# Moving GpSimd's reciprocal root for the input between two scatters of the preceding step

**Profiler page.** One profiled execution on the slowest core, in us unless ns is written; L12 is line 12 of the kernel. 1 busy time (PEld: TensorE's weight loads), 2 busy tenths in 40 slices (PEclk: granted clock), 3 DMA queues, 4 the chain that ended last, 5 costly groups with the idle time before them and its releaser, 6 DMA issues.

```text
span 539.6 us, 16107 instructions
## 1 busy us (share of the span) xinstructions
PE 408.6 (76%) x5587; PEld 318.6 (59%) x5587; DVE 341.9 (63%) x1062; ACT 263.8 (49%) x587; POOL 331.8 (61%) x282
## 2 busy tenths in 40 slices
PE   3463598888999999898988727799997988886100
PEld 2242476666777777676777613588886867665000
DVE  4785377888888788987877540477865545733200
ACT  1110355444665456565556520688896685764000
POOL 7442033377777777677765885038658786686683
PEclk9996799999999999999999968799999898989555
DMA  9997787588887887888895345346555454343331
GB/s 185 228 219 168 197 219 179 156 175 189 190 195 174 182 172 176 176 194 156 175 186 91 47 36 98 119 101 122 89 95 99 92 79 81 29 35 30 29 34 16
DMA packets 89045, 70.31 MB, mean 130 GB/s; under 512 B 8992, under 2 KB 75808, under 8 KB 88480
## 3 DMA queue, kind: packets, MB, share of 16 engines
q1 hardware_dynamic: 68208, 60.09, 43.8%
q0 software_dynamic: 20784, 9.53, 19.4%
HBM read 38.85 MB, written 30.74 MB: 129 GB/s over the span
## 4 chain that ended last, share of the span: by engine, by line
POOL 24%; issue 10%; PE 8%; DMA 8%; DVE 1%; SPq 1%; ACT 1%; POOLq 0%; DVEq 0%; ACTq 0%
POOL out L1421 16%; PE bank L470 7%; DMA out<-ys,row_token 6%; POOL queues L1332 5%; POOL base L1366 1%; PE bank L694 1%; DMA xs<-queues 1%; DMA queues<-rows,index 1%; SPq L354 0%; POOL parts L1395 0%; POOL rest L1392 0%; DMA q_pack<-maxT 0%; DVE ys L1229 0%; PE bank L725 0%; DVE xTp L1179 0%
## 5 line engine op out<-in xcount | busy, mean ns | idle before, releaser
L1421 POOL DMA_INDIRECT out<-ys,row_token x80 | 125.7, 1571 | 71.2 <-issue 47.9
L1332 POOL DMA_INDIRECT queues<-rows,index x64 | 100.0, 1562 | 19.2 <-issue 19.0
L918 DVE TENSOR_REDUCE maxima<-bank 128x4 f32<-128x512 f32 x128 | 87.2, 684 | 33.4 <-PE bank L470 31.6
L781 ACT ACTIVATE probs<-bank 128x512 f32<-128x512 f32 x128 | 76.4, 597 | 51.9 <-PE bank L470 51.2
L470 PE MATMUL bank<-xTp,w1p 128*128 128x512 f32 (+1 forms) x288 | 68.4, 391 | 10.2 <-DVE xTp L1179 10.2
L470 PE MATMUL bank<-k_pack,q_pack 128*64 128x128 bf16 x1024 | 54.4, 231 | 19.5 <-DMA k_pack<-k_scratch 17.7
L470 PEld LDWEIGHTS bank<-xTp,w1p 128*128 128x128 f32 x288 | 51.8, 207 | 20.7 <-DVE xTp L1179 12.3
L470 PE MATMUL bank<-q_pack,k_pack 128*128 128x64 bf16 x1024 | 52.6, 195 | 14.8 <-DMA q_pack<-maxT 14.2
L1287 DVE TENSOR_TENSOR hidp<-hid,hidp 128x512 fp32r<-128x512 f32 (+1 forms) x96 | 55.5, 600 | 13.2 <-ACT hidp L893 11.9
L470 PE MATMUL bank<-hidp,w2p 128*128 128x512 f32 (+1 forms) x288 | 62.3, 365 | 0.0
L889 ACT ACTIVATE hid<-bank 128x512 f32<-128x512 f32 (+1 forms) x96 | 53.0, 552 | 16.4 <-PE bank L470 16.2
(11 more groups left out here) (138 smaller groups left out, 677.1 us busy)
## 6 DMA issues: line engine op xcount, KB each, us to landing
k_pack<-k_scratch SPq DMA_DIRECT2D x64, 192.0 KB, 4.1
q_pack<-q_scratch SPq DMA_DIRECT2D x64, 128.0 KB, 3.2
queues<-empty SPq DMA_DIRECT2D x8, 682.5 KB, 7.4
xs<-queues SPq DMA_DIRECT2D x7, 650.0 KB
q_scratch<-parts SPq DMA_DIRECT2D x16, 192.0 KB
k_scratch<-parts SPq DMA_DIRECT2D x16, 192.0 KB
xin<-in_x SPq DMA_DIRECT2D x16, 128.0 KB, 3.4
cin<-in_ctx SPq DMA_DIRECT2D x16, 128.0 KB, 3.5
```

Of the source, the lines that this page charges most:

```text
L781: nc.scalar.activation(probs[u % 2][:], bb[u % 2][:], ACT.Exp).then_inc(S["prob_s"], 1)
L918: v.reduce_max(maxima[par][:, 4 * hg:4 * hg + 4, i2], ab[u % 2][:].rearrange("p (h c) -> p h c", c=P), AX).then_inc(S["max_s"], 1)
L1332: g.indirect_dma_start(queues, bass.IndirectOffsetOnAxis(ap=index[par][:, n:n + 1], axis=0), rows[par][:, n // TILES, n % TILES, :], None, ...
L1421: g.indirect_dma_start(out, bass.IndirectOffsetOnAxis(ap=row_token[par][0:n, t:t + 1], axis=0), ys[c][0:n, col // P, :], None, compute_op= ...
```

**Old kernel.**

| | before |
|---|---|
| median of 3 runs | 539.99 us (538.46 to 544.24) |
| span of the profiled execution | 539.6 us |
| busy over the span: PE, DVE, ACT, POOL | 76%, 63%, 49%, 61% |
| busy in the stretch 164.8 to 181.2 us (16.40 us): PE, DVE, ACT, POOL | 16.00, 14.37, 9.29, 12.06 us |
| busy in the stretch 197.6 to 214.0 us (16.40 us): PE, DVE, ACT, POOL | 15.54, 14.31, 9.02, 12.06 us |
| granted TensorE clock and DMA share in the latter | 1.00, 0.79 |
| POOL's waits for VectorE's var1, all at the start of the run | 25.2 us, 6 times |

**Task.**

```python
x = x + _L0_xattn_ref(_layernorm(x, axis=-1), ctx_1024, ctx_1024, ...)   # x: (16, 256, 128), 16 heads of 8
x = x + _L0_ffn_ref(_layernorm(x, axis=-1), router_w, w1, w2)            # 8 experts, top 2
...
def _layernorm(x, axis=-1, eps=1e-05):
    m = jnp.mean(x, axis=axis, keepdims=True)
    v = jnp.var(x, axis=axis, keepdims=True)
    return (x - m) / jnp.sqrt(v + eps)
...
# attention: rotary q and k, each query sees itself and the 64 keys before it
scores = jnp.einsum('bhqd,bhqwd->bhqw', q, k_win)
...
# experts: each expert has a queue with `capacity` places, filled in token order
logits = xf @ router_w.T
probs = jax.nn.softmax(logits, axis=-1)
k_probs, k_idx = jax.lax.top_k(probs, K)
...
buf = jnp.zeros((E, capacity, H), x.dtype).at[flat_e, slot].add(dispatched)
h = jax.nn.silu(jnp.einsum('ech,ehf->ecf', buf, w1))
out_buf = jnp.einsum('ecf,efh->ech', h, w2)
```

**Modification.** rstd1 for an input is made one step earlier in the program order of GpSimd: between the third and the fourth scatter of the preceding step, or at the end of that step if it has no scatters. The instruction and its waits are the same. Only the first input keeps its place at the head of the first step.

```diff
+            def scale_of_input(j):
+
+                if on(j):
+                    after(pool, "var1_s", 1, j)
+                    after(pool, "xn1_s", 2, j - 1)
+                    g.tensor_tensor(rstd1[:], var1[:], half_neg[:], ALU.pow).then_inc(S["rstd1_s"], 1)
+
             def rows_out(k, par, between):
 
                 j = k - 2
-                if not on(j):
-                    return
...
                 for n in range(2 * TILES):
                     g.indirect_dma_start(queues, ...)
+                    if n == 2:
+                        scale_of_input(k + 5)
...
-                if on(k + 4):
-                    after(pool, "var1_s", 1, k + 4)
-                    after(pool, "xn1_s", 2, k + 3)
-                    g.tensor_tensor(rstd1[:], var1[:], half_neg[:], ALU.pow).then_inc(S["rstd1_s"], 1)
                 if isinstance(k, int) and k == FIRST:
+                    scale_of_input(k + 4)
                     start()
...
-                rows_out(k, par, token_numbers)
+                if on(k - 2):
+                    rows_out(k, par, token_numbers)
+                else:
+                    scale_of_input(k + 5)
```

**Effect.** The edit saved 0.76% of the run time.

The changed kernel takes 536.13 us as a median of 20 runs (532.09 to 541.02), against 540.52 us for the kernel before in the same session: a ratio of 0.9924, with a 95% interval of 0.9903 to 0.9944. By the ratio it is 4.1 us faster (0.76% of 540.5 us); 9 us had been forecast.

The account below looks back on a forecast made before the run. GpSimd was taken to close the loop pacing the 16.38 us steady steps, with TensorE busy nearly throughout. Nine steps at 1.0 us less (15.4 us) save 9 us, giving 531 us, between 526 and 538.

Parts of the forecast that it names:

- the wait of GpSimd and VectorE for each other: Steady attention steps: VectorE waits 1.46 us for the root, GpSimd 1.56 us for rotated keys, once a step.
- the nine steps: Attention steps for inputs 7 to 15, where the root's new place stands between scatters; 1.0 us less forecast in each.
- VectorE's 1.46 us wait for the input's root: Steady attention step, before normalising: the root would end near 197.4 us, before VectorE wants it, so the 1.46 us should go.
- GpSimd's 1.56 us wait for the rotated keys ahead of qk: Steady attention step: some 1.25 us of the 1.56 us gained, after about 0.2 us lost to GpSimd's changed order.
- Steps should shorten by 1.0 us to 15.4 us, nine times: Attention steps for inputs 7 to 15: 15.4 us each, 1.0 us less, so 9 x 1.0 = 9 us.
- the sum: Nine steady attention steps at 1.0 us less each give 9 us; the start and expert stage keep their times.
- The one step without a root, 15.02 us long: Steady attention step without an input's root: still 15.02 us between first scatters, so not all of the gain will show.
- The way to a slower kernel, SyncE held up by the later output base: SyncE's next query and key loads wait for the base: 1 us more in nine steps, 549 us; chance of slower 0.05.

**Why the prediction was right in its mechanism and wrong in its size.**

The main cause of the measured outcome: the change took away the wait of GpSimd and VectorE for each other, but the nine steps on which it acts became only 0.57 us shorter (16.56 to 15.99 us) where 1.0 us had been forecast, and the step behind them, in which no input is left that needs a root, became 1.7 us longer (14.64 to 16.34 us, counted like the nine from qk, GpSimd's addition of the rotated queries and keys, to the next qk). So 4.1 us were gained (0.9924, 0.9903 to 0.9944) instead of the forecast 9.

What took the place of the mutual wait is shown in part. In the stretch from 105 to 246 us VectorE's 10.5 us of waiting for the root are gone, but its waiting for TensorE's scores grew from 5.5 to 9.5 us; TensorE waited 5.5 us for rows of maxima that SyncE sends; and SyncE, which had waited 6.3 us for GpSimd, waited 0.2 us for it. So SyncE's queue has no slack left after the change. That it alone sets the length of the nine steps is not shown. With two loads a step issued by ScalarE instead, SyncE waited 6.5 us for GpSimd again, and still the nine steps took 15.80 us each; the whole kernel gained about 2.2 us by the ratio, with overlapping intervals, and the same edit on the kernel before gained nothing (0.9991, 0.9956 to 1.0027). One added small load a step in SyncE's queue cost 10.3 us in the changed kernel and 1.5 us in the kernel before, which speaks for the queue; but in the traces the nine steps grew by 2.3 and 3.0 us, in both kernels only where TensorE's granted clock had fallen, so that the difference does not lie in them and is not explained.

- VectorE's 1.46 us wait for the input's root should go: it went. The root is made at 161.72 us, right after the third scatter, and VectorE comes to use it at 165.09 us without waiting. In the seven steps from 135 to 246 us it had waited 10.5 us in all; this wait is no longer in the list.
- GpSimd's 1.56 us wait for the rotated keys ahead of qk should shrink to 0.3 us: it shrank to 1.12 us in the typical step. GpSimd could have started, but the rotated keys came later than the forecast had it; the waits of VectorE for TensorE, and of TensorE for the maxima, are what the profile shows in their way.
- Steps should shorten by 1.0 us to 15.4 us, nine times: this is the step that failed, the term of the sum that was sized wrong. From qk to qk, the nine steps took 149.04 us before and 143.87 us after, 16.56 and 15.99 us each: 0.57 us a step, 5.2 us in all, of which 2.2 us fell in the first two steps. The sum looked for the next limit in GpSimd and TensorE's work alone. In the nine steps TensorE was busy for 134.27 us, 14.92 us a step, and idle for 1.07 us a step. SyncE was not in the sum as a limit, though its rows were in the trace of before: 16.56 us a step less 2.2 us of waiting that the profile names (13.6 and 6.3 us in nine steps) leave 14.3 us of other time, and after the change 15.99 less 2.0 leave 14.0 us. Of these waits the change could end the 0.7 us a step for GpSimd's parts (6.3 us in nine); the wait for its own stores stayed, and grew from 1.5 to 2.0 us a step. It is no fixed price, though: with one more load a step it was 1.5 us (13.5 us in nine).
- The one step without a root, 15.02 us long, was read as a step that TensorE and the rest can hold: it was not. The reading that the runs support is that it was short because SyncE had been waiting for GpSimd in the steps before it and stood ready: with SyncE's queue full the same step took 16.34 us from qk to qk, 1.7 us more than the 14.64 us before, and took that much of the 5.2 us back. With two loads a step taken off SyncE it took 14.81 us. The other runs go the same way: 14.44 and 14.71 us with the added load and with the moved loads in the kernel before, where SyncE waited for GpSimd; 15.82 and 15.70 us with the added load and with an added matmul in the changed kernel, where it hardly did.
- The way to a slower kernel, SyncE held up by the later output base, did not happen: the base is done at 165.51 us and SyncE comes to store it at 169.13 us.
- What stays open is what holds the nine steps at 15.99 us instead of 15.4. With two loads a step taken off SyncE, the kernel gained 2.2 us by the ratio (0.9 us by the medians of all runs) and not 6. A matmul of 0.46 us (its mean in the trace) added in each of sixteen steps cost about 2.8 us there and 1.3 us in the changed kernel, of the 7.4 us that it takes, with overlapping intervals; TensorE is near its limit, but its share is not settled. The transfers themselves were tested by no run: the DMA engines' busy share in the nine steps was 0.80 before, 0.82 after and 0.85 with the two loads moved, so 0.82 was no ceiling, but how much of SyncE's wait for its stores is their doing is not known. The first steady step also began 1.46 us later in the changed kernel's trace (102.77 against 101.31 us), while with two loads moved to ScalarE it began at 101.32 us; the traces of all these kernels differ there by up to 3 us, and no part of the difference is put down to the change.

On reading such a case, the Trainium skill helps in "Perfetto Trace Analysis", section "What 'DMA-bound' means": it names the sequencer that issues the transfers as a limit of its own, told by a track that is solid with DMA slices. This case agrees that such a queue can run out of room, but not in the sign: SyncE's slices, summed over all its rows of the step from 166.93 us, made up only 10.5 of 16.27 us, the rest being short gaps between issues and the wait for its stores, and yet it hardly waited for any engine.

**What to carry to other kernels.**

Before summing the gain of a wait that two engines have for each other, go through every engine that works in the same step, also the queue that only issues transfers: take its step less the waits that the change can end, and see how far below the present step that lies. A queue that waits for the engine you speed up may be the next limit: its wait (0.7 us a step here) is the room that it leaves as long as its other time stays the same. One short step between long ones is not a rate that the kernel can hold: it may be paid from slack that the slower steps had built up. And before a longer step is put down to an added instruction, compare steps at the same granted clock.

**What the runs showed of the hardware.**

A load of 128x4 elements occupies SyncE for 0.37 us in the trace. Sixteen of them cost the kernel 10.3 us where SyncE's queue was full and 1.5 us where it was not, but in neither trace was a steady step at a granted clock of 1.00 longer for it on average. The stores of the split queries and keys, three issues each, held SyncE for 1.50 and 1.78 us, and it could go on with the loads that read them back 3.7 us after the last of them had ended its issue (176.71 to 180.43 us). In the trace with the added load TensorE waited 1.64 us (it was busy for 0.36 us of the stretch from 150 to 152 us); its granted clock was 0.71 in the next 2 us and 0.50, the lower of its two levels, in the 2 us behind them, though it was busy all through both.
